# Expert layer of a transformer block: results gathered in the order of the tiles that hold them, and summed in PSUM

**Profile.** One profiled execution on the slowest core, in us unless ns is written; L12 is line 12 of the kernel. 1 busy time (PEld: TensorE's weight loads), 2 busy tenths in 40 slices (PEclk: granted clock), 3 DMA queues, 4 the chain that ended last, 5 costly groups with the idle time before them and its releaser, 6 DMA issues. The chain is left out here.

```text
span 1044.8 us, 18950 instructions
## 1 busy us (share of the span) xinstructions
PE 928.3 (89%) x5522; PEld 691.4 (66%) x5522; DVE 662.1 (63%) x1961; ACT 547.9 (52%) x1371; POOL 480.2 (46%) x614
## 2 busy tenths in 40 slices
PE   7979998997989899659999999897997879999973
PEld 4655555654757576457777776666885669999941
DVE  5866675682796889558777777661455644333365
ACT  5648886784342434347777777751222235555520
POOL 6013663543887878811132333252410066444675
PEclk9989999998999999969999999999999779999975
DMA  7658657434668758889777787626797045445754
GB/s 240 216 165 244 194 181 181 150 108 129 244 225 294 261 212 297 296 226 247 187 199 200 203 218 208 189 90 166 230 299 230 20 117 153 133 136 126 159 161 131
DMA packets 148023, 200.21 MB, mean 192 GB/s; under 512 B 21371, under 2 KB 89754, under 8 KB 147923
## 3 DMA queue, kind: packets, MB, share of 16 engines
q1 hardware_dynamic: 136162, 175.36, 55.0%
q0 software_dynamic: 6048, 16.52, 6.9%
q10 hardware_dynamic: 5712, 7.13, 2.4%
HBM read 121.37 MB, written 77.46 MB: 190 GB/s over the span
## 5 line engine op out<-in xcount | busy, mean ns | idle before, releaser
L990 DVE CUSTOM_DVE_ANT_0 a_sm<-a_sc,keep_mask_qk 128x512 f32<-128x512 f32 (+3 forms) x256 | 118.3, 483 | 64.3 <-PE a_sc L906 62.2
L721 DVE CUSTOM_DVE_ANT_0 rope_x<-a_sc,keep_mask_qk 128x512 bf16<-128x512 f32 (+3 forms) x256 | 112.1, 487 | 55.6 <-PE a_sc L616 50.7
L978 ACT ACTIVATE a_probs<-a_sm,a_neg 128x512 f32<-128x512 f32 (+3 forms) x256 | 140.1, 552 | 8.6 <-DVE a_neg L990 8.6
L1874 POOL DMA_INDIRECT ex_y<-an,keep_ids x78 | 75.3, 965 | 125.1 <-POOLq L61 65.3
L905 PE MATMUL a_sc<-a_ka,a_qa 128*128 128x512 f32 (+3 forms) x256 | 96.3, 377 | 27.2 <-POOL a_ka L887 19.4
L887 POOL CAST a_ka<-a_ka 64x512 fp32r<-64x512 f32 x64 | 38.9, 608 | 176.5 <-DMA a_qa<-qs 175.4
L1281 POOL TENSOR_TENSOR rope_rot<-rope_wqkv 128x512 f32<-128x512 f32 x64 | 94.2, 1490 | 32.9 <-DVE rope_wqkv L1346 32.9
L911 PE MATMUL a_tp<-keep_ident,a_probs 128*128 128x128 f32 x640 | 104.5, 280 | 0.0
L911 PEld LDWEIGHTS a_tp<-keep_ident,a_probs 128*128 128x128 f32 x640 | 74.6, 141 | 25.6 <-issue 17.4
L2008 DVE COPY ex_w<-keep_w 128x514 f32 x78 | 33.5, 430 | 90.7 <-ACT ex_hid L1958 88.2
L1231 PE MATMUL p_ub<-rope_km,rope_wh 128*128 128x512 f32 x256 | 82.0, 402 | 6.0 <-DVE rope_km L1336 6.0
(11 more groups left out here) (278 smaller groups left out, 2086.1 us busy)
## 6 DMA issues: line engine op xcount, KB each, us to landing
a_qa<-qs SPq DMA_DIRECT2D x128, 128.0 KB, 3.7
ks<-rope_rot SPq DMA_DIRECT2D x40, 256.0 KB, 3.2
qs<-rope_rot SPq DMA_DIRECT2D x40, 256.0 KB, 2.1
ye<-ex_ysb SPq DMA_DIRECT2D x78, 128.0 KB
rope_qm<-qs SPq DMA_DIRECT2D x64, 128.0 KB
rope_km<-ks SPq DMA_DIRECT2D x64, 128.0 KB
qs<-rope_qm SPq DMA_DIRECT2D x32, 256.0 KB, 2.5
vs<-rope_vout SPq DMA_DIRECT2D x16, 512.0 KB, 3.3
```

The lines of the kernel that those rows point to most:

```text
L721: return dve.tensor_tensor_reduce(out=junk[:, JUNK[qb]:JUNK[qb] + n], in0=src, in1=c.mask_qk[:, S - n:S], scale=1.0, scalar=-3e38, op0=ALU ...
L978: act.activation(probs[:, h % PR, rows(qb)], sm[:, h % SM, rows(qb)], ACT.Exp, bias=neg[:, h % 2, qb:qb + 1], scale=-1.0, accum_out=sums[: ...
L990: return dve.tensor_tensor_reduce(out=sm[:, h % SM, rows(qb)], in0=src[:, 0:n], in1=c.mask_qk[:, S - n:S], scale=-1.0, scalar=3e38, op0=AL ...
```

**Timings so far.**

| | us |
|---|---|
| median of 3 runs (1036.88 to 1048.63) | 1044.26 |
| the profiled execution | 1046.54 |
| its span | 1044.8 |

**Task.**

```
logits = an @ router_w + router_b
aff = softmax(logits)
topv, topi = top_k(aff, 3)
gates = sum(one_hot(topi, 31) * topv, over the three)
h = gelu(einsum('bsd,edh->besh', an, re_w1) + re_b1)
routed = einsum('bse,besh,ehd->bsd', gates, h, re_w2) + einsum('bse,ed->bsd', gates, re_b2)
return shared + routed + an + attn_out
```

**Patch.** Four things change together.

1. The three choices of a token are sorted by their place, so that the first is in the earliest tile (`key`). The scratch `ye` is laid out by tile, so that the place is the row to gather (`c.slots` is a copy of `key`). The weights of the sums are brought into the same order (`weight`).
2. POOL gathers in three sweeps over the 16 token tiles: first choices, second choices, third choices. Each gather of the first sweep waits until as many tiles are stored as its own 128 tokens need; the second sweep waits once for four token tiles, the third once for all tiles in use. The bounds are maxima over the tokens of a token tile: the keys are transposed on PE, reduced on DVE, brought to one row by PE, rounded on DVE (`bound_i`), and loaded into a register of POOL when they are needed. One ring of 30 slots serves tokens and results; the gathers of tokens run 12 ahead at the start and 21 at the end.
3. The bias products of all 16 token tiles go into all eight PSUM banks, two token tiles in a bank, after the loop. The sums `place = y * weight + place` are taken in PSUM; when the third sum of the second token tile of a bank is done, one addition of 512 columns adds the bank to `c.base`, and two stores leave.
4. The gates are transposed in the tile loop, in steps 46, 50, 54 and 58, and copied by ACT in the step after.

The core of the diff:

```diff
-                        rest = t["ye"].rearrange("(p n) d -> p n d", n=NT)[:, least:least + some, :]
+                        rest = t["ye"].rearrange("(n p) d -> p n d", n=NT)[:, least:least + some, :]
...
-        XR, YR, RING = 12, 4, 10
-        FREE = RING - XR // TOPK
-        ADDS = TOPK + 1
+        RING, YR = 30, 4
+        GROUP, FEWEST = 4, TOK * TOPK // P
...
-        ye = t["ye"].rearrange("(p n) d -> n p d", n=NT)
+        ye = t["ye"].rearrange("(n p) d -> n p d", n=NT)
+        KEYS_AT, BOUNDS_AT, GATES_AT = 16, 32, (46, 50, 54, 58)
...
+        def sum_bank(j):
+
+            return (bb + hb + yb + tb)[j]
...
+            def ahead(n):
+
+                return 12 + 10 * n // NT
+
+            def slot_free(q):
+
+                last = q - RING
+                if 0 <= last < NT:
+                    pool.wait_ge(turned, last + 1)
+                elif last >= NT:
+                    pool.wait_ge(summed, last - NT + 1)
...
-            tiles = pool.value_load(c.experts[0:1, P - 1:P], min_val=TOK * TOPK // P, max_val=NT)
-            pool.wait_ge(ye_done, tiles)
-            pool.wait_ge(gate_ready, 1)
-            pool.nop(nofuse=True)
-            for i in range(TILES):
-                if i == FREE:
-                    pool.wait_ge(turned, NT)
-                ge(pool, summed, ADDS * (i - RING + 1))
-                for k in range(TOPK):
...
+            pool.wait_ge(slots_ready, 1)
+            pool.wait_ge(bounds_ready, 1)
+            for k in range(TOPK):
+                for i in range(TILES):
+                    q = NT + TILES * k + i
+                    slot_free(q)
+                    if k == 0:
+                        tiles = pool.value_load(bound_i[0:1, i:i + 1], min_val=FEWEST, max_val=NT)
+                    elif k == 1 and i % GROUP == 0:
+                        tiles = pool.value_load(bound_i[0:1, TILES + i // GROUP:TILES + i // GROUP + 1], min_val=FEWEST, max_val=NT)
+                    elif k == 2 and i == 0:
+                        tiles = pool.value_load(c.experts[0:1, P - 1:P], min_val=FEWEST, max_val=NT)
+                    if k == 0 or k == 1 and i % GROUP == 0 or k == 2 and i == 0:
+                        pool.wait_ge(ye_done, tiles)
+                        pool.nop(nofuse=True)
+                    pool.indirect_dma_start(out=slot(q), out_offset=None, in_=t["ye"],
...
+                if r in GATES_AT:
+                    b = GATES_AT.index(r)
...
+                    for i in range(SB):
+                        mm = pe.transpose(bb[b % 2][0:E, P * i:P * i + P], gate[:, SB * b + i, :], c.ident[:, :])
+                    mm.then_inc(g_turned, 1)
+                if r == KEYS_AT:
+                    pe.wait_ge(keyed, 1)
+                    pe.transpose(bb[0][0:TOPK * TILES, 0:P], key[:, :, :].rearrange("p k i -> p (k i)"), c.ident[:, :]).then_inc(keys_turned, 1)
+                if r == BOUNDS_AT:
+                    pe.wait_ge(keys_reduced, 1)
+                    pe.matmul(bb[1][0:1, 0:TOPK * TILES], top_key[:, :], c.ident[0:TOPK * TILES, 0:TOPK * TILES],
+                              start=True, stop=True).then_inc(bounds_mul, 1)
+
...
+            pe.wait_ge(h_done, NT)
+            pe.wait_ge(y_copied, NT)
             for i in range(TILES):
...
+                if i == 0:
+                    pe.wait_ge(g_copied, B)
+                pe.matmul(sum_bank(i // 2)[:, D * (i % 2):D * (i % 2) + D], gateT[:, P * i:P * i + P], b2[:, :], start=True, stop=True)\
+                  .then_inc(b_mul, 1)
...
+            for k in range(TOPK):
+                for i in range(TILES):
+                    n = TILES * k + i
+                    q = NT + n
+                    dve.wait_ge(arrived[q % RING], 16 * (q // RING + 1))
+                    ge(dve, summed, n - TILES + 1)
+                    if k == 0:
+                        dve.wait_ge(b_mul, 2 * (i // 2) + 2)
+                    place = sum_bank(i // 2)[:, D * (i % 2):D * (i % 2) + D]
+                    dve.scalar_tensor_tensor(out=place, in0=slot(q), scalar=weight[:, k, i:i + 1],
+                                             in1=place, op0=ALU.mult, op1=ALU.add).then_inc(summed, 1)
+                    if k == TOPK - 1 and i % 2:
+                        dve.wait_ge(summed, n + 1)
+                        pair = c.base[:, i - 1:i + 1, :].rearrange("p i d -> p (i d)")
+                        dve.tensor_add(pair, pair, sum_bank(i // 2)[:, :]).then_inc(whole, 1)
```

More of the change, by code:

```diff
@@ L1805, in _ @@
             then(dve.tensor_scalar(part[:, :, :], pos[:, :, :], 1.0 / P, (P - 1) / (2.0 * P), ALU.mult, ALU.subtract))
-            then(dve.tensor_scalar(c.tile_no[:, :, :], part[:, :, :], ROUNDER, ROUNDER, ALU.add, ALU.subtract))
-            tick.add(dve.tensor_copy(tile_h[:, :, :], c.tile_no[:, :, :]))
-            then(dve.scalar_tensor_tensor(out=c.row[:, :, :], in0=c.tile_no[:, :, :], scalar=-float(P), in1=pos[:, :, :],
+            then(dve.tensor_scalar(tile_no[:, :, :], part[:, :, :], ROUNDER, ROUNDER, ALU.add, ALU.subtract))
+            tick.add(dve.tensor_copy(tile_h[:, :, :], tile_no[:, :, :]))
+            then(dve.scalar_tensor_tensor(out=row[:, :, :], in0=tile_no[:, :, :], scalar=-float(P), in1=pos[:, :, :],
                                           op0=ALU.mult, op1=ALU.add))
-            row_k = tick.add(dve.tensor_copy(row_h[:, :, :], c.row[:, :, :]))
+            row_k = tick.add(dve.tensor_copy(row_h[:, :, :], row[:, :, :]))
             dve.wait_ge(spread, 1)
@@ L1868, in tile, with slot @@
             return 0 <= n < NT
+        def slot(q):
+            return ring[:, q % RING, :]
+        def sum_bank(j):
+            return (bb + hb + yb + tb)[j]
         @block.gpsimd
         def _(pool):
-            for n in range(NT):
-                ge(pool, turned, n - XR + 1)
-                pool.indirect_dma_start(out=xg[:, n % XR, :], out_offset=None, in_=t["an"],
-                                        in_offset=bass.IndirectOffsetOnAxis(ap=c.ids[:, n:n + 1], axis=0)).then_inc(gathered[n % XR], 16)
@@ new lines, in slot_free @@
+            def slot_free(q):
[4 more added lines that the diff above has]
+                    pool.wait_ge(summed, last - NT + 1)
+            for n in range(NT):
+                ge(pool, turned, n + 1 - ahead(n))
+                pool.indirect_dma_start(out=slot(n), out_offset=None, in_=t["an"],
+                                        in_offset=bass.IndirectOffsetOnAxis(ap=c.ids[:, n:n + 1], axis=0)).then_inc(arrived[n % RING], 16)
@@ L1984, in close_mix, with over_places, gate_of, aside @@
-            def close_mix(r):
-                dve.wait_ge(closing, r)
+            tick = Tally(tick_s)
+            def over_places(x):
+                return x.rearrange("p (o i) -> p o i", o=1).to_broadcast([P, TOPK, TILES])
+            p0, p1, p2 = (c.pos[:, k, :] for k in range(TOPK))
+            def gate_of(k):
+                return c.gates[:, :, k:k + 1].rearrange("p i o -> p o i").to_broadcast([P, TOPK, TILES])
+            def aside(r):
                 if r < 2:
                     half = c.base[:, TILES - SB + 2 * r:TILES - SB + 2 * r + 2, :].rearrange("p i d -> p (i d)")
-                    dve.tensor_add(half, half, c.last[r]).then_inc(closing, 1)
+                    tick.add(dve.tensor_add(half, half, c.last[r]))
@@ L1994, in close_mix @@
                 elif r == 4:
-                    dve.tensor_tensor(c.gates[:, :, 0:TOPK], c.top_ex[:, :, :],
-                                      inv[:, :].rearrange("p (i o) -> p i o", o=1).to_broadcast([P, TILES, TOPK]), ALU.mult)\
-                       .then_inc(closing, 1)
+                    dve.tensor_tensor(key[:, 1, :], high[:, :], middle[:, :], ALU.min)
+                    dve.tensor_tensor(key[:, 2, :], high[:, :], middle[:, :], ALU.max).then_inc(keyed, 1)
                 elif r == 5:
-                    dve.scalar_tensor_tensor(out=slotf[:, :, :], in0=c.row[:, :, :], scalar=float(NT), in1=c.tile_no[:, :, :],
-                                             op0=ALU.mult, op1=ALU.add).then_inc(closing, 1)
+                    dve.wait_ge(keyed, 1)
```

130 lines of the change are left out of this document (73 added, 57 removed).

**Effect.** Run time went down by 0.89%.

| | before | changed |
|---|---|---|
| median of 20 runs each, us | 1044.63 | 1038.49 |
| range of the runs | 1036.88 to 1051.91 | 1026.69 to 1044.52 |
| profiled execution | 1046.54 | 1040.45 |
| its span | 1044.8 | 1038.7 |

The ratio is 0.9911, with a 95% interval of 0.9889 to 0.9934; it leaves out runs that the comparison counts as disturbed, and the two medians alone give 0.9941. The forecast was a span of 1038.1 and 1037.5 off the median. The total is right. Two of its terms are not, and they cancelled; that they did is luck.

The account below looks back on a forecast made before the run. PE alone paces the tile loop, POOL's 48 gathers the tail. First gather 963.4, plus 60.8 for 47 steps, 6.2 for loads and 7.7 behind the last gather: span 1038.1, 1037.5 off the median; range 1030.5 to 1047.

Parts of the forecast that it names:

- When the first gather may start: POOL's first result gather: needs 55 tiles, not 62, so starts at 963.4 instead of 975.76.
- The tile loop: PE's tile loop: added transposes and a small product cost 1.9 us; the extra DVE work costs nothing.
- POOL in the sweeps: POOL's 48 result gathers: 47 steps take 60.8 us, 20 bound loads add 6.2; last gather starts at 1030.4.
- began afresh: POOL's gap of 0.30 behind every gather, taken as evidence against hidden loads.
- rival A: POOL's sweeps: loads hidden, gather 31 held by the first sum; span 1034.0, 1033.5 off the median; chance 0.42.
- Both signs that the prediction set for A: POOL's gathers: steps of 1.3 throughout, and an idle stretch ahead of gather 31 released by the first sum.
- Behind G: From the last gather's start to the span's end: landing, sum, pair add, store and second store, 7.7 us.
- DVE as a bound: DVE's tail: 48 sums, 8 pair adds from 1004.3, 0.40 a sum; done by 1029.3, ahead of the last gather's sum.
- about 0.4: PE's bias products after the loop: the second follows the first about 0.4 us behind.
- DVE never waiting in the tail: DVE after the loop: listed sign that the forecast is wrong, with sums into PSUM too dear.

Follow-up runs that it names:

- e4: Changed kernel with every gather of the first sweep waiting for all used tiles; ratio to the kernel before 1.0016.
- e5: Changed kernel with the gates transposed and copied after the loop again; one run, 1034.76 us.
- e9: Changed kernel with one further bound load and wait ahead of each gather of the first sweep; one run, 1039.01 us.
- e3: Changed kernel with three further bound loads and waits ahead of each gather of the first sweep; one run, 1052.41 us.
- e11: Changed kernel with the float32 bias products over 128 rows, bias rows 31 to 127 filled with zeros; ratio to the kernel before 0.9902.
- e7: Changed kernel with six unused transposes filling PE's idle gap between the loop and the bias products; one run, 1029.74 us.
- e10: Changed kernel with sums taken in SBUF, every second sum waiting for the one before it; ratio to the kernel before 0.9892.
- e2: Changed kernel with the sixteen bias products in bf16, gates and biases rounded to it; ratio to the kernel before 0.9927.
- e8: Changed kernel with sums taken in SBUF, each sum waiting for the one before it; ratio to the kernel before 0.9887.
- e6: Changed kernel with each bias product replaced by one of 256 columns over 128 rows of other data; one run, 1033.05 us.
- e1: Changed kernel with sums taken in SBUF on c.base, product awaited only before the pair's add; ratio to the kernel before 0.9984.

**Why the prediction was right, and where it wasn't.**

**When the first gather may start.** 963.4 was forecast, 963.75 measured; e4 confirms that this term carries the gain. The reading of the bounds and of the queue's order holds.

**The tile loop.** +1.9 was forecast for the last result copy; it starts 2.3 later (1000.74 to 1003.04), 2.6 by the loop's own length. From the first result copy to the last it is 2.18: 1.75 for the gates (153.31 against e5's 151.56), where 1.7 was taken, and 0.43 for the keys' transpose and the small product, where 0.2 was. DVE's and ACT's extra work is hidden, as costed: PE is busy 40.00 of the 40.00 us from 960 in both.

```profile
960.00:1000.00 40.00, 40.00 (x285) 36.97 (x284) 15.32 (x40) 20.50 (x61) 27.96 (x28) 1.00 0.56 157
```

**POOL in the sweeps.** This step failed. "I take 0.31: 20 x 0.31 = 6.2" is 0: the 29 steps to gather 30 have a mean of (1001.50 - 963.75) / 29 = 1.30 us. The price per load was not too high (e9 and e3 give 0.56 to 0.66); the error was to put it in series, with DVE's idle time as the nearest row. POOL's uniform gap of 0.30 was taken as a sign that each gather "began afresh", and it isn't one. In its place came rival A: gather 31 held by the first sum, 4.17 us after gather 30 instead of 1.25, then 17 steps of 1.249. So 6.2 was too much for the loads, and the hold of 4.17 - 1.25 = 2.9 was left out. Both signs that the prediction set for A came. The last gather starts at 1026.90; A gave 1026.3, the forecast 1030.4.

**Behind G, and DVE as a bound.** The step "behind G: 7.7" failed too, in the other direction: it is 1038.7 - 1026.90 = 11.8. The prices of DVE's work were right: 0.39 for a sum into PSUM (1.57 for four) where 0.40 was taken, 1.52 for a pair with its add (1033.18 - 1031.66) as was taken. What was left out is that in the first sweep each pair of sums waits for its two products. The prediction priced the first product and the second's distance, "about 0.4", and no more; sixteen at 0.43 would have been nearly hidden (in e11 the sweep takes 6.8), but some eleven of them ran at the lower clock, and the sweep took 11.4 us instead of 6.4. DVE's last add ended at 1034.08 + 0.69 = 1034.77, 5.5 us later than the 1029.3 of the forecast (0.6 of that is the later start) and became the bound.

The sign was in the trace of before. The windows have the clock at 0.57 for the last 45 us, and one token tile's bias product, two entries, reads there:

```profile
1010.62 1.19 PE L1948 MATMUL ex_bb<-ex_b,keep_ow 31*128 31x256 f32 x2 [0.97 <-DVE keep_base L2025]
```

against 1.13 for two of them at 1002.85. It cost nothing there, since PE was idle beside it, and so it was passed over.

The two errors are -3.5 (1026.90 for 1030.4) and +4.1 (11.8 for 7.7): together +0.6, the distance between 1038.7 and 1038.1. So the number was right for half of its reasons, and by luck: with the clock's late fall and e7's tail the same sum would give a span of 1038.7 - (35.66 - 33.42) = 1036.5, an estimate, 1.6 under the forecast. The test that the prediction set itself said as much: "DVE never waiting in the tail" was on the list of what is wrong. In the trace DVE waits there for PE alone, never for a gather, though not because sums into PSUM are dear.

Versions of the whole computation with a shorter tail are e10 (30.79), e2 (32.15, with the bias products rounded), e8 (32.74), e11 (32.95) and e7 (33.42, by the late fall). The timed ratios to the kernel before of the four that have one, 0.989 to 0.993, don't stand apart from the changed kernel's 0.9911 at this scatter.

**What to carry to other kernels.**

When work is taken off one engine's path, price the step that the next engine then waits for at the clock its own stretch of the trace shows: PE's products cost 0.43 us each at a granted clock of 1.00 and 0.85 at 0.50, and an engine that idles at half clock costs nothing until something waits for it. A small instruction ahead of a long one in the same queue is to be priced from what it lies beside: one load per gather was free, the second cost 0.66. And when a total comes out right, check its terms by the timeline, for two of these were off by about 4 us each.

**What the runs showed of the hardware.**

- The granted clock fell from 1.00 to 0.50 while PE was busy without a pause, during sixteen float32 products over 31 rows, in all nine traces that run them one after the other, 2.3 to 4.8 us after the first of them; over 128 rows it stayed at 1.00 through all sixteen (e6, e11).
- A gather on POOL took 8.41 us under an unbroken row of DVE sums with two operands in SBUF (e1, one gather of four), and at most 1.21 when the row had a pause after every sum or every second one (e8, e10).
- A load into a register of POOL with its wait costs 0.56 to 0.66 us when nothing hides it (e3, e9), and nothing when one stands between two gathers (the changed kernel).
- A sum that reads and writes PSUM takes 0.48 us, as one in SBUF does.
